# One gather per block of edges instead of one per pair of block and node tile, in the two graph layers of a four-layer network

**Profiler page.** How to read it: one execution, slowest core, us unless ns; L and a number is a source line. 1 busy time by engine, 2 the same in 40 slices (tenths; PEclk the granted TensorE clock), 3 DMA queues, 4 the chain that set the end, 5 groups by cost and what they waited for, 6 DMA issues and landing times.

```text
span 5391.9 us, 90065 instructions
## 1 busy us (share of the span) xinstructions
PE 3725.8 (69%) x19908; PEld 2912.6 (54%) x19909; DVE 3202.5 (59%) x10583; ACT 1444.0 (27%) x5938; POOL 3567.6 (66%) x3742
## 2 busy tenths in 40 slices
PE   4666666666666666779986666667666776666598
PEld 3555555555555555446664545555555555555356
DVE  5555555555555555773345656666566666665774
ACT  3210000000000000241133444444444444444132
POOL 4777777777777777204337777777777777777550
PEclk8787777777787887879997777666667767776798
DMA  5333333333333333100015555555555555554001
GB/s 162 104 104 103 104 104 104 104 104 104 104 104 104 103 104 104 34 16 0 0 42 156 154 156 155 156 157 156 155 156 155 155 157 155 155 157 136 13 0 48
DMA packets 227674, 585.49 MB, mean 109 GB/s; under 512 B 64755, under 2 KB 92901, under 8 KB 227470
## 3 DMA queue, kind: packets, MB, share of 16 engines
q0 software_dynamic: 161456, 444.68, 28.6%
q1 hardware_dynamic: 66014, 138.99, 7.7%
HBM read 563.17 MB, written 20.26 MB: 108 GB/s over the span
## 4 chain that ended last, share of the span: by engine, by line
POOL 31%; PE 28%; issue 22%; DVE 9%; DMA 5%; DVEq 3%; ACT 1%; POOLq 1%; SPq 0%; ACTq 0%
POOL G L619 15%; PE PB L1529 12%; POOL G L562 8%; POOL A L619 7%; DMA G<-hTab,IDX 4%; PE PB L1606 3%; PE PB L1619 3%; DVE A L753 2%; DVEq L414 2%; PE PB L1806 2%; PE PB L1731 2%; PE PB L1738 2%; PE PB L1532 1%; DVE A L763 1%; DVE S L751 1%
## 5 line engine op out<-in xcount | busy, mean ns | idle before, releaser
L562 POOL DMA_INDIRECT G<-hTab,IDX x1664 | 1594.8, 958 | 547.1 <-issue 432.6
L1529 PE MATMUL PB<-S,G 128*128 128x128 f32 x6656 | 1274.6, 353 | 773.6 <-DMA G<-hTab,IDX 314.2
L1529 PEld LDWEIGHTS PB<-S,G 128*128 128x128 f32 x6656 | 1117.5, 253 | 863.6 <-DVE A L763 444.8
L619 POOL DMA_INDIRECT G<-zTab,IDX x1112 | 1088.1, 979 | 406.4 <-issue 400.9
L1699 PE MATMUL PB<-A,S 128*128 128x260 f32 x1664 | 720.3, 602 | 259.5 <-DVE A L1098 258.9
L763 DVE TENSOR_TENSOR A<-A,PB 128x384 f32 x832 | 458.0, 550 | 696.4 <-PE PB L1532 695.0
L1699 PE MATMUL PB<-A,w 128*128 128x260 f32 x1664 | 615.3, 506 | 326.8 <-DVE w L1093 326.4
L751 DVE TENSOR_SCALAR S<-iota,DLS,WS 128x128 f32<-128x128 f32 x1664 | 588.6, 354 | 183.8 <-issue 96.1
L1699 PEld LDWEIGHTS PB<-A,S 128*128 128x128 f32 x1664 | 474.7, 301 | 390.5 <-issue 287.1
L619 POOL DMA_INDIRECT A<-zTab,IDX x552 | 540.0, 978 | 168.1 <-issue 164.2
L1699 PEld LDWEIGHTS PB<-A,w 128*128 128x128 f32 x1664 | 399.9, 253 | 426.2 <-DVE w L1093 345.1
(11 more groups left out here) (328 smaller groups left out, 4424.7 us busy)
## 6 DMA issues: line engine op xcount, KB each, us to landing
A<-dlTab SPq DMA_DIRECT2D x208, 512.0 KB
G<-hTab,IDX POOLq DMA_INDIRECT x1664
G<-zTab,IDX POOLq DMA_INDIRECT x1112
A<-zTab,IDX POOLq DMA_INDIRECT x552
zTab<-G SPq DMA_DIRECT2D x49, 130.0 KB, 1.9
hTab<-G SPq DMA_DIRECT2D x49, 128.0 KB, 1.7
XH<-in_x_dram SPq DMA_DIRECT2D x3, 2048.0 KB, 16.1
out_dram<-XH SPq DMA_DIRECT2D x48, 128.0 KB
```

Source lines behind the costliest of these rows:

```text
L562: pool.indirect_dma_start(GU[:, j * NU + s, :], None, hTab, bass.IndirectOffsetOnAxis(ap=IDXU[:, j * NU + s:j * NU + s + 1], axis=0)).then ...
L619: pool.indirect_dma_start(ROWS2[j % 3][:, s, :], None, zTab, bass.IndirectOffsetOnAxis(ap=IDX[:, j % 3, s:s + 1], axis=0)).then_inc(rows2_ ...
L1529: nc.tensor.matmul(PB[g][:, k * P:(k + 1) * P], GU[:, j * NU + g * SUB + b, k * P:(k + 1) * P], S[:, g, b, :], start=(b == 0), stop=(b == ...
```

**Starting point.**

| What | us |
|---|---|
| Median of three runs (5393.31 to 5400.44) | 5394.24 |
| The profiled execution's own time | 5393.88 |
| Its span in the trace | 5391.9 |
| Busy TensorE / VectorE / ScalarE / GpSimd | 3725.8 / 3202.5 / 1444.0 / 3567.6 |
| First gather pass, first to last gather | about 98 to 2198 |
| Idle GpSimd ahead of the first gather of pass 1 / pass 2 | 40.5 / 67.9 |
| Linear stages after pass 1 | about 2205 to 2340 |
| Second gather pass, first to last gather | about 2850 to 4977 |

**Computes.**

```python
# layer 1: x is normalised, then
msgs = edge_vals[:, None] * x[edge_src]
agg = jax.ops.segment_sum(msgs, edge_dst, num_segments=N)
y = agg + eps_weight * x
h = jax.nn.relu(_batchnorm(y @ w1.T, gamma1, beta1))
y = h @ w2.T
...
# layer 3: z = projection of x to 4 heads of 64
e = jax.nn.leaky_relu(e_src[src] + e_dst[dst], negative_slope=0.01)
e_exp = jnp.exp(e - m[dst])          # m: maximum of e by dst
alpha = e_exp / segment_sum(e_exp, dst, num_segments=n)[dst]
out = segment_sum(alpha[:, :, None] * z[src], dst, num_segments=n)
```

**Modification.** GpSimd no longer walks over pairs. It gathers the 782 blocks in order, two blocks (four gathers) to a unit of a ring: four units in the first pass, eight in the second. Its index operand is the table of sources itself, and its code is straight-line, without a loop. A new table gives for each pair the block's number and the node tile in one word; the engines that read rows take the ring position from it. SyncE passes on that a unit has landed, and when a slot is free. In the first pass the one-hot is now the stationary operand and a pair's sum lies node by feature; the transposes that were made of `h` ahead of the pass are made of the sums behind it. In the second pass ScalarE copies each block's four score columns to a small buffer, and issues the loads of destination rows in SyncE's stead.

```diff
+def words_of(nc, tab, lo, k, engine):
+    _, v = nc.values_load_multi_w_load_instructions(tab[:, bass.ds(lo, k)], [engine], min_val=0, max_val=NB * WIDTH - 1, ...)
+    return v
+def rows_at(word, blocks, width):
+    return ((word >> 6) & (blocks - 1)) * (SUB * width)
+UB = 2
+BUNITS = NB // UB
+RING, FREED = 4, 2
+RING2, FREED2 = 8, 6
...
+            def pass_on(u, j, i):
+                if j == 0:
...
+                    due[:] = [..., *counts_of(nc, done_tab, lo, k, mybir.EngineType.SP)]
+                sp.wait_ge(rows_in[j], (i + 1) * UB * SUB * 16)
+                sp.sem_inc(landed, UB)
+                if past(u, FREED):
+                    sp.wait_ge(part_ready, due[j])
+                    sp.sem_inc(slot_free, 1)
+            over(sp, BUNITS, RING, pass_on)
...
-            def gather(n, j, i):
-                pool.wait_ge(idx_ready, n + 1)
-                if past(n, 4):
-                    pool.wait_ge(part_ready, UG * (n - 3))
-                pool.sem_inc(gather_turn, 1)
-                for s in range(NU):
-                    pool.indirect_dma_start(GU[:, j * NU + s, :], None, hTab,
-                                            bass.IndirectOffsetOnAxis(ap=IDXU[:, j * NU + s:j * NU + s + 1], axis=0)).then_inc(rows_in[j], 16)
-            over(pool, UNITS, 4, gather)
+            for u in range(BUNITS):
+                j = u % RING
+                if u >= RING:
+                    pool.wait_ge(slot_free, u - RING + 1)
+                for c in range(UB * SUB):
+                    pool.indirect_dma_start(GU[:, j * UB * SUB + c, :], None, hTab,
+                                            bass.IndirectOffsetOnAxis(ap=SRCT[:, u * UB * SUB + c:u * UB * SUB + c + 1], axis=0)).then_inc(rows_in[j], 16)
...
             def edge_sum(n, j, i):
-                pe.wait_ge(rows_in[j], (i + 1) * NU * 16)
+                if j % 2 == 0:
+                    at[:] = words_of(nc, where_tab, n * UG, 2 * UG, mybir.EngineType.PE)
+                    due[:] = counts_of(nc, land_tab, n * UG, 2 * UG, mybir.EngineType.PE)
+                pe.wait_ge(landed, due[(j % 2) * UG + UG - 1])
                 for g in range(UG):
...
-                    for k in range(KC):
-                        for b in range(SUB):
-                            nc.tensor.matmul(PB[g][:, k * P:(k + 1) * P], GU[:, j * NU + g * SUB + b, k * P:(k + 1) * P],
-                                             S[:, g, b, :], start=(b == 0), stop=(b == SUB - 1))
+                    for b in range(SUB):
+                        nc.tensor.matmul(PB[g][:, 0:D], S[:, g, b, :], G[:, ds(row + b * D, D)], start=(b == 0), stop=(b == SUB - 1))
...
-            over(pe, T, 8, turn_h)
+            def turn_y(c, s, n=4, np_=P):
...
+                for k in range(KC):
+                    for m in range(n):
+                        last = nc.tensor.transpose(PB[4 + 2 * s + k][:, m * P:m * P + np_], YD[0:np_, c * 4 + m, k, :], ident[0:np_, 0:np_])
+                    last.then_inc(y_turned, 1)
...
-            over(pool, BODIES, 6, gather2)
+            for u in range(BUNITS):                     # the same, of zTab into R2
+                j = u % RING2
+                if u >= RING2:
+                    pool.wait_ge(slot_free, BUNITS - FREED + u - RING2 + 1)
...
+            def stage_es(n, half, words, due):          # ScalarE, second pass
+                wait_apart(act, landed2, due, act_turn)
+                for g in range(HALF):
+                    rows = A[:, ds(rows_at(words[g], RING2 * UB, ROW) + ring0, SUB * ROW)].rearrange("p (s r) -> p s r", r=ROW)
+                    last = nc.scalar.activation(ES[:, half, g * SUB:(g + 1) * SUB, :], rows[:, :, D:ROW], ACT.Copy)
+                last.then_inc(es_ready, 1)
```

More of the change, by code:

```diff
@@ L29 @@
 IN_RANGE = "a tile's number counts T - 1 comparisons, so that it lies in 0 ... T - 1 for any edges"
+IN_WHERE = "a block's number times WIDTH and a tile's number: both are clamped to what exists"
 SPREAD = 40.0
@@ L35 @@
 UNITS = GROUPS // UG
+UB = 2
+BUNITS = NB // UB
+RING, FREED = 4, 2
+RING2, FREED2 = 8, 6
+WIDTH = 64
 NU = UG * SUB
@@ L71, in over, with tile_of, counts_of, of_slot_n @@
         body(n, n % unroll, n // unroll)
+def words_of(nc, tab, lo, k, engine):
+    _, v = nc.values_load_multi_w_load_instructions(tab[:, bass.ds(lo, k)], [engine], min_val=0, max_val=NB * WIDTH - 1,
+                                                    skip_runtime_bounds_check_because=IN_WHERE)
+    return v
+def tile_of(word):
+    return word & (WIDTH - 1)
+def rows_at(word, blocks, width):
+    return ((word >> 6) & (blocks - 1)) * (SUB * width)
+def counts_of(nc, tab, lo, k, engine):
+    _, v = nc.values_load_multi_w_load_instructions(tab[:, bass.ds(lo, k)], [engine], min_val=1, max_val=1 << 16)
+    return v
 def of_slot(j, slots):
     return (T - 1 - j) // slots + 1
+def of_slot_n(j, slots, n):
+    return (n - 1 - j) // slots + 1
 def past(n, k):
@@ L145, in build @@
         TK = sb("TK", [P, GC * P], i32)
+        where_tab, land_tab, done_tab = TK[32:33, :], TK[64:65, :], TK[96:97, :]
         S = sb("S", [P, 2, SUB, P])
@@ L151, in build @@
         S1 = A[:, T * 384:T * 384 + SUB * P].bitcast(bf16).rearrange("p (g b n) -> p g b n", g=2, b=SUB)
-        IDX = sb("IDX", [P, 3, NS], i32)
         DLS = sb("DLS", [P, 3, NS])
+        ES = sb("ES", [P, 2, NS, GH])
         WS = sb("WS", [P, 4 * NU])
-        IDXU, DLU = (b[:, :, :].rearrange("p a b -> p (a b)") for b in (IDX, DLS))
+        DLU = DLS[:, :, :].rearrange("p a b -> p (a b)")
         ident = sb("ident", [P, P])
@@ L167, in build @@
         kk = A[:, 2048:2048 + GC * P]
-        tcmp = work[0:T - 1, 0:GC * P]
+        tcmp = A[0:T - 1, 5120:5120 + GC * P]
+        blk = A[:, 6144:6144 + GC * P]
         thr = sb("thr", [P, 2])
@@ L175, in build @@
         RS = sb("RS", [P, T])
-        HS = sb("HS", [P, 2, D])
+        HST = sb("HST", [P, 4 * D])
+        HS = HST[:, 0:2 * D].rearrange("p (s d) -> p s d", d=D)
         HT = G[:, 2048:4096].rearrange("p (s d) -> p s d", d=D)
@@ L218, in build @@
         Z4 = G[:, 1024:1024 + 4 * (D + 2 * GH)].rearrange("p (s r) -> p s r", s=4)
-        TT = sb("TT", [P, 2, KC, P])
+        TT = HST[:, 2 * D:4 * D].rearrange("p (s k n) -> p s k n", s=2, k=KC)
         EM = sb("EM", [P, T, 2 * GH])
         H2 = A[:, 0:T * ROW].rearrange("p (t r) -> p t r", r=ROW)
[L224 to L230, removed]
+        ring0 = T * ROW
+        US = G[:, :].rearrange("p (s r) -> p s r", r=ROW)
+        R2 = A[:, ring0:ring0 + RING2 * UB * SUB * ROW].rearrange("p (s r) -> p s r", r=ROW)
+        ROWB = [rows4[:, :, :], HST[:, :].rearrange("p (g e) -> p g e", g=HALF)]
         SR = [S[:, 0, :, :], S[:, 1, :, :]] + [w12[:, 0, i, :].rearrange("p (b n) -> p b n", b=SUB) for i in range(2)]
@@ L285, in build @@
         act_step = sem("act_step")
[L286 to L290, removed]
-        tab_in = [sem(f"tab_in{i}") for i in range(2)]
+        tab_in = [sem(f"tab_in{i}") for i in range(2)]
+        src_in = [sem(f"src_in{i}") for i in range(2)]
+        landed = sem("landed")
+        tab_dve = sem("tab_dve")
+        tab_pe = sem("tab_pe")
+        slot_free = sem("slot_free")
         tabf_ready = sem("tabf_ready")
@@ L299, in build @@
         h_stored = [sem(f"h_stored{i}") for i in range(8)]
-        h_turned = sem("h_turned")
+        y_turned = sem("y_turned")
+        y_kept = sem("y_kept")
         h_kept = sem("h_kept")
@@ L304, in build @@
         idx_ready = sem("idx_ready")
-        rows_in = [sem(f"rows_in{i}") for i in range(4)]
+        rows_in = [sem(f"rows_in{i}") for i in range(RING2)]
         gather_turn = sem("gather_turn")
@@ L369, in build @@
         rowb_in = [sem(f"rowb_in{i}") for i in range(2)]
-        idx2_ready = sem("idx2_ready")
-        rows2_in = [sem(f"rows2_in{i}") for i in range(3)]
+        landed2 = sem("landed2")
+        es_ready = sem("es_ready")
         dls_ready = sem("dls_ready")
@@ L410, in build @@
         z_stored = [sem(f"z_stored{i}") for i in range(4)]
+        ROWS1 = [16 * UB * SUB * of_slot_n(j, RING, BUNITS) if j < RING else 0 for j in range(RING2)]
         def tiles_of(lo, k, engine):
@@ L426, in _, with load_src @@
         def _(sp):
+            def load_src(j):
+                n = min(P, NBP - j * P)
+                sp.dma_start(tg[0:n, j % 2, 1, :].bitcast(i32), src.rearrange("(b e) -> b e", e=BLK)[j * P:j * P + n, :]).then_inc(src_in[j % 2], 16)
             xv = x[0:(T - 1) * P, :].rearrange("(t p) d -> p t d", p=P)
             sp.dma_start(lastI[:, :], dst.rearrange("(a b e) -> a b e", a=1, e=BLK)[:, :, BLK - 1]).then_inc(last_in, 16)
+            for j in range(2):
+                load_src(j)
             for i in range(3):
@@ L460, in _ @@
                 sp.dma_start(dlTab[j * P:(j + 1) * P, :], tf[:, j % 2, 0, :]).then_inc(dl_stored, 16)
+                if j + 2 < GC:
+                    load_src(j + 2)
                 sp.wait_ge(dl_stored, 16 * (j + 1))
@@ L467, in _ @@
```

(163 more changed lines are left out.)

36 lines of the change are left out of this document (15 added, 21 removed).

**Outcome.** Change in run time: -4.4%.

The kernel after takes 5159.41 us (median of four runs, 5158.52 to 5162.5), the kernel before 5394.17 in the same comparison: a ratio of 0.9563 with a 95% interval of 0.9547 to 0.958. The change saves 235 us. The profiled execution took 5159.8 us, with a span of 5158.0.

A forecast was written before the change was run, and what follows sets the result against it. GpSimd's gather pace was taken to bound both passes: 5394 - 254 (fewer gathers) + 26 (moved transposes) - 10 (shorter prologue) + 25 (handoff stalls) = 5181 us; predicted 5180, between 5115 and 5330.

The forecast's parts named there:

- The pace of the gathers: Both passes: GpSimd's gathers at 1.263 and 1.283 us each, a hundred fewer saving 126 and 128 us, 254 together.
- Room in the consumers: Both passes: TensorE and VectorE can follow; TensorE waits 1.5 us for every four pairs, the gathers give back about 0.6.
- TensorE's eight new table words for four pairs: Pass 1 loop: they cost about twice VectorE's 0.97 us for four, mostly in a gap where TensorE waits for VectorE.
- Stalls at the handoff: Both passes: GpSimd waits for landing and SyncE; 4.81 us against some 5.05 a unit, so small stalls, 25 us.
- The moved transposes: 98 transposes move from prologue into the first linear stage, where TensorE is busy: 25.8 us given back.
- gain in the prologue: Ahead of pass 1: without the 98 transposes the prologue gets shorter by perhaps 10 us.
- The feared way to a slower kernel: Both passes: handoff and TensorE's table words set about 5.7 us a unit, some 5660 us; slower had chance 0.08.

**Why the prediction held, and which of its terms did not.**

The main cause of the gain is the number of gathers: 1564 in place of 1664 in each of two passes that move at the pace at which GpSimd issues them, about 1.26 and 1.29 us a gather. In the kernel before, with 104 and 103 gathers left out and nothing else changed, the time fell from 5394 to 5132.3 us, where the pace alone gives 5131. In the kernel after, with the 100 gathers put back into each pass, it rose to 5405.9 us, above the kernel before. Two other limits do not explain it. The 16 DMA engines were busy 35% and 51% of the two passes before, 36% and 54% after. TensorE's mean granted clock in the passes rose from 0.79 and 0.71 to 0.81 and 0.77, but the time for each gather stayed (1.263 and 1.283 us before, 1.259 and 1.287 after).

**The pace of the gathers (right).** The prediction divided busy plus idle time by the number of gathers, got 1.263 and 1.283 us, and so 126 and 128 us for a hundred fewer. The passes shrank by 132.3 and 121.7 us, together 254.0 against 254. That the sum is met to the microsecond is luck, as two misses of some 6 us cancel: the pace is 1969.1 / 1564 = 1.259 in pass 1 and 2013.1 / 1564 = 1.287 in pass 2.

**Room in the consumers (right).** The prediction read from TensorE's and VectorE's waits for rows that they could follow. This was the weak point, since in pass 1 the chain of waits of the kernel before ran more through TensorE and VectorE than through GpSimd. Two runs bear it out: with 104 gathers fewer in pass 1 of the kernel before, its consumers followed at the full 1.263 us each, and those of the kernel after, given only three of four gathers, went down to 8.25 us for four pairs in pass 1 and 8.43 in pass 2, where the kernel after needs 9.47 and 9.68. So the margin behind the gathers is about 13% as that run shows it, with TensorE at a mean granted clock of 0.91 and 0.82; at the 0.81 and 0.77 of the kernel after it may be smaller. The prediction also put TensorE's eight new table words for four pairs at twice VectorE's 0.97 us for four. In the trace of the kernel after, TensorE's queue takes 0.50 us (median) for a load of four, so 1.0 for the eight, without the register operations behind them. What they cost the loop was not tried by itself; the pace of 8.25 us has them in it.

**Stalls at the handoff (wrong: 25 us foretold, none found).** GpSimd may start a unit of four gathers only when the last but one has landed and SyncE has passed it on. The prediction set a landing of 4.81 us, read as counted from the end of the last gather of pass 1, against the 5.05 us of a unit's four gathers, and allowed 25 us for stalls. The kernel after waits 0.4 us for the handoff in the whole run. Two steps failed in the reading. The 4.81 us count from the start of the gather, not from its end, as GpSimd's timeline of the kernel before shows:

```profile
2196.85 0.94 POOL L562 DMA_INDIRECT G<-hTab,IDX  x1 [0.30 <-issue]
2198.10 0.94 POOL L562 DMA_INDIRECT G<-hTab,IDX  x1 [0.30 <-issue]
```

The chain's landing began at 2198.10, where the last gather starts, so it ended 3.87 us after that gather's end. And that one landing was not typical. When GpSimd was let into a unit only after the unit right ahead of it had landed, the kernel took 6558.1 us in one run, the median from issue to landing was 2.7 us in pass 1 and 2.8 in pass 2, and GpSimd stood still about 2.2 us between units instead of 0.30. So about 2.2 us have to fit under 5, not 4.8. The Trainium skill, in Perfetto Trace Analysis (DMA Instruction — SWDGE (GPSIMD)), says that the bar of such a DMA (its recorded span) ends when its descriptors are written and not when the data are there; the trace of that run agrees, with bars of 0.95 to 0.96 us and landings of 2.7 to 2.8. The Trainium skill's DMA: Bandwidth & Descriptors (Anatomy of one DMA — SWDGE (gpsimd) path) gives about 2.0 us plus bytes / 436e3 for one DMA, an estimate of 2.3 us for 128 rows of 1 KB; the 2.7 us measured lie 0.4 above it.

**The moved transposes (cost oversized, gain in the prologue wrong).** The prediction added 26 us to the linear stage, to which the 98 transposes moved, and took 10 from the prologue, +16. The stage between ScalarE's square root of the degrees and the first ReLU grew by 14.4 us, and the prologue did not shrink (+0.5). The net of 14.9 is near the 16 only because the two misses cancel. ScalarE's timeline, first of the kernel before, then of the kernel after:

```profile
2211.73 5.43 ACT L1303 ACTIVATE A<-A 128x6272 f32<-128x6272 f32 x1 [26.52 <-DVE A L770]
...
2263.81 2.93 ACT L1328 ACTIVATE A<-A,bns 128x512 f32<-128x512 f32 x4 [0.82 <-DVE bns L817]
```

```profile
2081.89 5.43 ACT L1379 ACTIVATE A<-A 128x6272 f32<-128x6272 f32 x1 [22.58 <-DVE A L844]
...
2148.34 2.93 ACT L1404 ACTIVATE A<-A,bns 128x512 f32<-128x512 f32 x4 [0.82 <-DVE bns L891]
```

From the end of the first to the start of the second are 46.6 us before and 61.0 after. The 98 transposes were busy 25.8 us in the prologue and 12.7 in their new place:

```profile
L1652 PE MATMUL PB<-ident,A 128*128 128x128 f32 (+1 forms) x98 | 12.7, 273 | 0.8 <-DVE A L837 0.8
```

TensorE's mean granted clock was 0.71 from 60 to 97 us before, and 0.90 from 2078 to 2150 us after. TensorE stood idle 7.9 us ahead of the transposes in the old place and 0.8 in the new one. The mean of one fell from 405 to 273 ns, and the shortest of the old place already took 272, so their time there was too long for the new place; how much of that was the clock and how much the waits is not shown.

The prologue kept its length because a second path into the first gather was nearly as long. Before, the chain of waits ran through the last transposes and ScalarE's copies behind them; after, it ran through the stores of the table:

```profile
92.58 0.70 PE PB L1515 x2
...
97.67 0.95 POOL G L562
```

```profile
96.05 1.73 DMA hTab<-G
97.78 0.40 issue
98.17 0.95 POOL G L627
```

The stores were issued from 64.1 to 95.1 us before and from 65.5 to 96.0 after. At their median landing of 1.7 us the last one before was in place near 96.8 (an estimate), less than a microsecond ahead of the first gather. The prediction's 10 us left this path out.

The sum of the prediction was 5394 - 254 + 16 + 25 = 5181 us, the time 5159.4. The difference is the handoff's 25 us, less some 4 by which the stretches outside the passes grew more than 16. The feared way to a slower kernel, in which the handoff and TensorE's table words set a pace of 5.7 us a unit, did not come: a unit takes 1969.1 / 391 = 5.04 us in pass 1 and 5.15 in pass 2, both its four gathers and nothing else.

**What to carry to other kernels.**

When one engine's instruction stream sets the pace and its instructions all cost nearly the same (0.95 to 0.98 us here), count the instructions: the gain of leaving some out is their number times the pace, so long as the consumers' waits show room. Check that room by leaving out some of the work in the old kernel, which takes a few lines, before a rewrite that takes hundreds. For a ring, compare the landing and handoff, counted from the end of the unit's last instruction, with the issue time of the units that may run ahead; one landing at the end of a stage is no sample of it.

**What the runs showed of the hardware.**

- Straight-line code for 3128 gathers brought no stalls. The instruction queue moved 3.10 MB in place of 1.52, and the idle time ahead of a gather inside pass 1 was never over 0.3 us; the pace there was 0.004 us a gather better than with the loop.
- A gather's cost on GpSimd hardly depended on where its index column lies (a small staged buffer or the table itself): 958 and 955 ns busy in pass 1, 978 to 979 and 983 in pass 2, and 0.30 us of issue in all of them.
- A load of four table words into registers took 0.50 us in TensorE's queue and 0.97 us in VectorE's (medians in pass 1 of the kernel after).
